# A message-passing layer on one core: panels written out, y tiles prefetched in the last panel, layer-norm statistics in PSUM

**Profile.** The page is one execution under the profiler, slowest core; times in us unless marked ns, Lnnn a source line. Parts: engine busy times, 40 slices in busy tenths (PEclk is TensorE's granted clock), DMA queues, the critical chain, the costliest instruction groups (busy, mean ns, idle before and its releaser), DMA issues.

```text
span 1862.6 us, 32900 instructions
## 1 busy us (share of the span) xinstructions
PE 1738.9 (93%) x8448; PEld 1494.0 (80%) x8448; DVE 1319.2 (71%) x2306; ACT 1306.5 (70%) x4152; POOL 1307.9 (70%) x1030
## 2 busy tenths in 40 slices
PE   4887999999999999999999999999999999999766
PEld 3666888878887888878888788878888788887655
DVE  6996777767776777767777677767777677776556
ACT  4666777767777777767777677767777677775333
POOL 3565777767777777767777677767777677775332
PEclk9999999999999999999999999999999999999789
DMA  9987998889898888979899798979988898998462
GB/s 267 290 243 198 266 257 231 258 229 251 234 270 241 218 258 249 271 195 269 239 268 237 223 269 231 260 212 267 242 251 257 214 257 243 261 265 224 122 174 80
DMA packets 308265, 441.87 MB, mean 237 GB/s; under 512 B 12384, under 2 KB 164192, under 8 KB 308064
## 3 DMA queue, kind: packets, MB, share of 16 engines
q1 hardware_dynamic: 291936, 423.14, 82.9%
q10 hardware_dynamic: 16128, 16.39, 2.8%
HBM read 422.97 MB, written 16.52 MB: 236 GB/s over the span
## 4 chain that ended last, share of the span: by engine, by line
PE 85%; DVE 7%; DMA 3%; issue 3%; SPq 1%; ACT 1%; ACTq 0%; DVEq 0%
PE out L443 12%; PE out L441 12%; PE out L442 11%; PE tr L359 11%; PE out2a L420 6%; PE out2a L423 6%; PE out2a L426 6%; PE out2b L420 6%; PE out2b L423 6%; PE out2b L426 6%; DMA squares<-in_adj 1%; DVE col_lo L797 1%; DMA acc<-y_rows 1%; PE proj L387 1%; DVE col_t L780 1%
## 5 line engine op out<-in xcount | busy, mean ns | idle before, releaser
L345 POOL TENSOR_TENSOR row_lo<-odd,row_hi 128x512 fp32r<-128x512 f32 x512 | 657.5, 1295 | 273.3 <-ACT row_hi L542 272.5
L345 POOL TENSOR_TENSOR row_lo<-even,row_hi 128x512 fp32r<-128x512 f32 x512 | 660.3, 1299 | 266.2 <-ACT row_hi L542 265.2
L553 ACT ACTIVATE col_hi<-tr 128x512 fp32r<-128x512 f32 x512 | 306.0, 598 | 424.0 <-PE tr L359 423.4
L359 PE MATMUL tr<-ident,even 128*128 128x128 f32 x2048 | 563.8, 276 | 35.6 <-issue 23.7
L797 DVE TENSOR_TENSOR col_lo<-col_t,col_hi 128x512 fp32r<-128x512 f32 x512 | 353.4, 690 | 223.2 <-ACT col_hi L553 223.2
L797 DVE TENSOR_TENSOR col_lo<-tr,col_hi 128x512 fp32r<-128x512 f32 x512 | 351.7, 687 | 208.8 <-ACT col_hi L553 186.2
L441 PE MATMUL out<-col_hi,h_hi 128*128 128x512 f32 x1024 | 451.6, 441 | 39.0 <-DVE col_lo L797 31.2
L359 PEld LDWEIGHTS tr<-ident,even 128*128 128x128 f32 x2048 | 411.1, 201 | 58.0 <-issue 36.3
L780 DVE STREAM_TRANSPOSE col_t<-squares 128x512 f32<-128x512 f32 x512 | 367.0, 717 | 95.8 <-DMA squares<-in_adj 59.3
L443 PE MATMUL out<-col_hi,h_lo 128*128 128x512 f32 x1024 | 409.8, 400 | 0.0
L442 PE MATMUL out<-col_lo,h_hi 128*128 128x512 f32 x1024 | 402.3, 393 | 0.0
(11 more groups left out here) (75 smaller groups left out, 1737.8 us busy)
## 6 DMA issues: line engine op xcount, KB each, us to landing
even<-in_adj SPq DMA_DIRECT2D x128, 1024.0 KB, 6.8
squares<-in_adj SPq DMA_DIRECT2D x256, 512.0 KB, 10.5
odd<-in_adj SPq DMA_DIRECT2D x128, 1024.0 KB, 13.2
rows<-in_x ACTq DMA_DIRECT2D x16, 256.0 KB, 3.3
hp_hi<-h_hi_rows SPq DMA_DIRECT2D x15, 256.0 KB, 12.9
hp_lo<-h_lo_rows SPq DMA_DIRECT2D x15, 256.0 KB, 12.3
y_rows<-rows ACTq DMA_DIRECT2D x15, 256.0 KB, 8.3
acc<-in_x SPq DMA_DIRECT2D x8, 256.0 KB, 9.7
```

The lines of the kernel that those rows point to most:

```text
L345: nc.gpsimd.tensor_tensor(row_lo[:, k % RING, :], row_tile(k), row_hi[:, k % RING, :].bitcast(F32), ALU.subtract).then_inc(row_lo_done, 1)
L359: return nc.tensor.transpose(tr[k // 2 % 2][:, P * t:P * t + P], source.rearrange("p (k c) -> p c k", c=Q)[:, tile, :], ident[:, :])
L553: nc.scalar.activation(col_hi[:, slot, :], source, ACT.Copy, accum_out=colsum[:, Q * c + tile, half:half + 1]).then_inc(col_hi_done, 1)
```

**Timings so far.**

| | before |
|---|---|
| time, median of 3 runs | 1870.96 us (1869.05 to 1875.66) |
| the profiled execution: its own time / its span | 1864.42 us / 1862.6 us |
| TensorE busy over the span | 1738.9 us (93%) |
| VectorE, ScalarE, GpSimd busy | 71%, 70%, 70% |
| first panel, 0 to 163 us: TensorE busy / VectorE busy / DMA share | 117.67 us / 139.29 us / 0.93 (251 GB/s) |
| first loop iteration, panels 1 and 2, 163 to 383 us: TensorE busy | 210.99 us of 220 |
| one loop iteration, panels 3 and 4, 383 to 597 us: TensorE busy / DMA share | 211.23 us of 214 / 0.89 (245 GB/s) |
| 380 to 390 us: TensorE busy / granted clock | 5.99 us of 10 / 0.83 |
| last panel, 1672 to 1850 us: TensorE busy / granted clock / DMA share | 135.37 us of 178 / 0.88 / 0.55 |
| after it, 1850 to 1863 us: TensorE busy | 7.91 us of 13 |
| bytes moved by DMA | 441.87 MB |
| GpSimd row_lo subtraction, 128x512, x1024 | 1295 and 1299 ns each |

**Task.**

```python
def _layernorm(x, axis=-1, eps=1e-05):
    m = jnp.mean(x, axis=axis, keepdims=True)
    v = jnp.var(x, axis=axis, keepdims=True)
    return (x - m) / jnp.sqrt(v + eps)

def _message(X, A, W):
    deg = jnp.sum(A, axis=1, keepdims=True)
    A_norm = A / jnp.where(deg > 0, deg, 1.0)
    return A_norm @ X @ W

# x (8192, 128), adj (8192, 8192), W_in and W_out (128, 128), all float32
h = jnp.maximum(_layernorm(x, axis=-1), 0.0)
x = x + _message(h, adj, W_in) + _message(h, adj.T, W_out)
```

**Modification.** The loops over panels are written out in Python, so that the instructions of all 16 panels stand one behind another. In the last panel y of chunk c is loaded to the hp_hi or hp_lo buffer 0, which that panel does not use, two chunks ahead of its turn; the projection of a chunk on TensorE moves from unit 2 to unit 0 of its block, its addition on VectorE from the following block to the same block, and its store from two blocks later to one block later. Chunk 11 leaves the tail. Of the layer norm, mean and variance, 1/std and the batch statistics lie in the PSUM bank `proj` instead of in `out1_sb` in SBUF, and the Newton step takes three operations instead of four.

```diff
@@ -67,7 +67,7 @@
     REGIONS = len(QUAD_REGIONS)
     QUAD_TILES = TILES // 2
     FINISHED_IN = {2: 0, 4: 2, 5: 1, 6: 4, 7: 3, 8: 6, 9: 5, 10: 8, 11: 7, 12: 10, 13: 9, 14: 12, 15: 11}
-    TAIL = (11, 13, 15)
+    TAIL = (13, 15)
     FINISH_ORDER = list(FINISHED_IN.values()) + [13, 15, 14]
     assert D == P and PANELS == BLOCKS and PAIRS % BUFS == 0 and UNITS % RING == 0
     assert sorted(FINISH_ORDER) == list(range(BLOCKS))
@@ -139,12 +139,6 @@
         hp_lo = sb("hp_lo", [P, 2, Q, D], F32R)
         rows = sb("rows", [P, Q, D])
         out1_sb = sb("out1_sb", [P, BW])
-        mean_var = out1_sb[:, 0:2 * TILES].rearrange("p (t v) -> p t v", v=2)
-        var_eps = out1_sb[:, 2 * TILES:3 * TILES]
-        std = out1_sb[:, 3 * TILES:4 * TILES]
-        rstd = out1_sb[:, 4 * TILES:5 * TILES]
-        stats = out1_sb[:, 5 * TILES:5 * TILES + 12 * Q].rearrange("p (t v) -> p t v", v=6)
-        newton = out1_sb[:, 6 * TILES:6 * TILES + 4 * Q].rearrange("p (n t) -> p n t", n=2)
 
         row_deg, row_max, row_safe, row_rdeg = (sb(n, [P, Q]) for n in ("row_deg", "row_max", "row_safe", "row_rdeg"))
         col_max, col_safe, col_rdeg = (sb(n, [P, TILES]) for n in ("col_max", "col_safe", "col_rdeg"))
@@ -156,6 +150,15 @@
         out1 = pb("out1")
         proj = pb("proj")
         col_t = [pb("col_t0"), pb("col_t1")]
+
+
+        mean_var = proj[:, 0:2 * TILES].rearrange("p (t v) -> p t v", v=2)
+        var_eps = out1_sb[:, 0:TILES]
+        std = out1_sb[:, TILES:2 * TILES]
+        rstd = proj[:, 4 * TILES:5 * TILES]
+        stats = proj[:, 5 * TILES:5 * TILES + 12 * Q].rearrange("p (t v) -> p t v", v=6)
+        newton = out1_sb[:, 2 * TILES:2 * TILES + 2 * Q]
+        newton_rstd = proj[:, 6 * TILES:6 * TILES + 2 * Q]
 
 
         x_loaded = [sem(f"x_loaded{g}") for g in range(len(X_GROUPS))]
@@ -221,13 +224,17 @@
 
             return 2 * (k // PAIR) + k % 2, k % PAIR // 2
 
-        def chunk_tile(c):
+        def y_tile(c):
 
             if c == BLOCKS - 2:
                 return rows[:, :, :]
             if c in TAIL:
                 return even[:, 0, TAIL.index(c), :].rearrange("p (q d) -> p q d", d=D)
-            return x_sb[:, place(c):place(c) + Q, :]
+            return (hp_hi if plain(c) else hp_lo)[:, 0].bitcast(F32)
+
+        def out_tile(c):
+
+            return rows[:, :, :] if c == BLOCKS - 2 else x_sb[:, place(c):place(c) + Q, :]
 
         def y_sem(c):
@@ -325,9 +332,8 @@
             store_h(BLOCKS - 1)
             sp.wait_ge(h_stored, 16 * 2 * (BLOCKS // 2 + Q * BLOCKS // 2))
             load_hp(1, 1)
-            with sp.Fori(0, LAST // 2) as i:
-                load_pairs(2 * i + 1, 0)
-                load_pairs(2 * i + 2, 1)
+            for p in range(1, LAST):
+                load_pairs(p, (p + 1) % 2)
             load_pairs(LAST, None)
@@ -346,7 +352,7 @@
                                             ALU.subtract).then_inc(row_lo_done, 1)
 
             split_units(0)
-            with pool.Fori(1, PANELS) as p:
+            for p in range(1, PANELS):
                 split_units(p)
@@ -395,7 +401,7 @@
                     b, q, slot = k // Q, k % Q, k % RING
                     if k == Q and not first:
                         project_panel(p - 1)
-                    if q == 2 and last and b in FINISHED_IN:
+                    if q == 0 and last and b in FINISHED_IN:
                         project_chunk(FINISHED_IN[b])
                     ahead = k + AHEAD
                     transposes = k % 2 == 0 and not (last and ahead >= UNITS)
@@ -450,9 +456,8 @@
                 transpose(0, t)
             transpose(0, Q - 1).then_inc(transposed, 1)
             multiply_units(0)
-            with pe.Fori(0, LAST // 2) as i:
-                multiply_units(2 * i + 1, 1, i + 1)
-                multiply_units(2 * i + 2, 0, i + 1)
+            for p in range(1, LAST):
+                multiply_units(p, p % 2, (p + 1) // 2)
             multiply_units(LAST, 1, PANELS // 2, last=True)
             project_chunk(BLOCKS - 3, col_t[0])
             project_chunk(BLOCKS - 1, tr[0])
@@ -477,24 +482,26 @@
                 if c in TAIL:
                     act.wait_ge(transposed, HALF * LAST + Q * (PAIRS - 1))
                     act.wait_ge(row_lo_done, UNITS * LAST + PAIR * (PAIRS - 2) + Q)
+                elif c >= 2:
+                    act.wait_ge(cols_added, FINISH_ORDER.index(c - 2) + 1)
                 else:
-                    act.wait_ge(cols_projected, FINISH_ORDER.index(c) + 1)
+                    act.wait_ge(row_used, UNITS * LAST)
                 act.wait_ge(y_stored, 16 * (LAST if block_of(c) == LAST - 1 else LAST - 1))
                 if plain(c):
-                    act.dma_start(flat(chunk_tile(c)), panel_rows(y_rows, block_of(c))).then_inc(y_sem(c), 16)
+                    act.dma_start(flat(y_tile(c)), panel_rows(y_rows, block_of(c))).then_inc(y_sem(c), 16)
                 else:
                     for a in range(Q):
-                        act.dma_start(chunk_tile(c)[S * a:S * a + S], quad_rows(y_rows, c, a)
+                        act.dma_start(y_tile(c)[S * a:S * a + S], quad_rows(y_rows, c, a)
                                       ).then_inc(y_sem(c), 16)
 
             def store_out(c):
 
                 act.wait_ge(cols_added, FINISH_ORDER.index(c) + 1)
                 if plain(c):
-                    act.dma_start(panel_rows(out, block_of(c)), flat(chunk_tile(c))).then_inc(out_stored, 16)
+                    act.dma_start(panel_rows(out, block_of(c)), flat(out_tile(c))).then_inc(out_stored, 16)
                 else:
                     for a in range(Q):
-                        act.dma_start(quad_rows(out, c, a), chunk_tile(c)[S * a:S * a + S]).then_inc(out_stored, 16)
+                        act.dma_start(quad_rows(out, c, a), out_tile(c)[S * a:S * a + S]).then_inc(out_stored, 16)
 
             def store_last():
@@ -568,11 +575,14 @@
                         if b == 5 and q == 0:
                             load_rows(p)
                     if last:
+                        if b == 0 and q == 2:
+                            load_y(0)
+                            load_y(1)
                         if b - 1 in FINISHED_IN and q == 1:
-                            load_y(FINISHED_IN[b - 1])
-                        if b - 2 in FINISHED_IN and q == 2:
-                            store_out(FINISHED_IN[b - 2])
-                        if b == BLOCKS - 1 and q == 3:
+                            store_out(FINISHED_IN[b - 1])
+                            if FINISHED_IN[b - 1] + 2 < BLOCKS - 3:
+                                load_y(FINISHED_IN[b - 1] + 2)
+                        if b == BLOCKS - 1 and q == 2:
                             for c in TAIL:
                                 load_y(c)
@@ -583,12 +593,11 @@
             high_half_h(1)
             load_rows(0)
             split_units(0, 0)
-            with act.Fori(0, LAST // 2) as i:
-                split_units(2 * i + 1, 1)
-                split_units(2 * i + 2, 0)
+            for p in range(1, LAST):
+                split_units(p, p % 2)
             split_units(LAST, 1, last=True)
             copy_out1(LAST)
-            store_out(FINISHED_IN[BLOCKS - 2])
+            store_out(FINISHED_IN[BLOCKS - 1])
             for c in TAIL:
                 store_out(c)
             store_last()
@@ -598,7 +607,7 @@
         @block.vector
         def _(dve):
 
-            STATS, NORM = 2 * Q + 2 * Q, 5
+            STATS, NORM = 2 * Q + 2 * Q, 4
             def tiles_of(j):
                 return slice(2 * Q * j, 2 * Q * j + 2 * Q)
@@ -625,20 +634,18 @@
             def inverse(j, step):
 
 
-                a, b = newton[:, 0, :], newton[:, 1, :]
                 if step == 0:
                     dve.wait_ge(std_done, j + 1)
                     op = nc.vector.reciprocal(rstd[:, tiles_of(j)], std[:, tiles_of(j)])
                 else:
                     dve.wait_ge(norm_step, NORM * j + step)
+                r = rstd[:, tiles_of(j)]
                 if step == 1:
-                    op = nc.vector.tensor_tensor(a, rstd[:, tiles_of(j)], rstd[:, tiles_of(j)], ALU.mult)
+                    op = nc.vector.scalar_tensor_tensor(newton, var_eps[:, tiles_of(j)], -0.5, r, ALU.mult, ALU.mult)
                 if step == 2:
-                    op = nc.vector.tensor_tensor(b, a, var_eps[:, tiles_of(j)], ALU.mult)
+                    op = nc.vector.tensor_tensor(newton, newton, r, ALU.mult)
                 if step == 3:
-                    op = nc.vector.tensor_scalar(a, b, -0.5, 1.5, ALU.mult, ALU.add)
-                if step == 4:
-                    op = nc.vector.tensor_tensor(b, rstd[:, tiles_of(j)], a, ALU.mult)
+                    op = nc.vector.scalar_tensor_tensor(newton_rstd, newton, 1.5, r, ALU.add, ALU.mult)
                 op.then_inc(norm_step, 1)
 
             def normalise(c):
@@ -647,7 +654,7 @@
                 for q in range(Q):
                     t = Q * c + q
```

(32 more changed lines are left out.)

**After the run.** Faster: a run takes 4.2% less time than it did.

The changed kernel takes 1792.97 us (median of 4 runs, 1789.14 to 1796.04), the kernel before in the same comparison 1871.89 us (1869.05 to 1875.66). The ratio is 0.9576, with an interval of 0.955 to 0.9602: 79 us less.

The account below looks back on a forecast made before the run. TensorE was taken to bound the kernel except in three places: loop edges, last panel and first panel. Their gains, 34 + 36 + 14 = 84 us, led to a predicted 1787 us, range 1768 to 1812 us.

Parts of the forecast that it names:

- the first two: Six loop edges of TensorE, 34 us less, and the last panel's waits for VectorE's additions, 36 us less.
- The third: First panel: VectorE's tiny 128x8 operations shrink with an operand in PSUM; about 24 us leave VectorE, 14 us counted.
- no loop edges: TensorE at six loop edges: 4.0 us idle plus 1.7 us low clock each, absent when written out; 34 us less.
- The feared price of written-out code: All panels: code fetched on queues shared with data; 8 us stall per panel, ending about 1900 us; chance of slower 0.03.
- the order of the last panel: Last panel: addition over before the next projection, y there; 178 us falls to some 142 us, 36 us less.
- the first panel: First panel, VectorE-bound (139 of 163 us busy): about 24 us leave VectorE, 14 us counted, DMA share already 0.93.

**Why the prediction came out right, and where a term was wrong.**

The time of 1793 us lies 6 us above the 1787 us that I had forecast, and in the range. The forecast was a sum of three gains, 34 + 36 + 14 = 84 us. The mechanism and the size of the first two were right: they are the main cause, and alone they measured 32 and 38 us. The third was mis-sized: alone it measured 3.8 us. That the total of 79 us is so near 84 is in part luck, because some 5 us of it show in none of the three parts alone.

**Main cause, first half: no loop edges.** The sum took 34 us for six edges of the hardware loop, 4.0 us of idle TensorE and 1.7 us of low clock each (the granted clock of 0.83 over 10 us is a mix of the full 2.4 GHz and the lower level of 1.2 GHz, to which it fell behind the idle stretch). Panels 1 to 14 became 34.3 us shorter in the trace (a round of the loop with two of them, which I had put at 213.6 us, took 215.1 us on average; written out, two mostly take 209.1); with the panels written out alone the kernel took 1840.13 us, 32 us less than 1871.83. With the loop put back for TensorE alone the changed kernel took 33.9 us more, with six gaps of 23.7 us in total and a granted clock of 0.83 behind the one looked at. So it is TensorE's own way round the loop that idles it, and not a wait for another engine. The Trainium skill, in "Runtime: NRT & Kernel Launch", section "Instruction fetch mechanics", says that fetching is sequential and that a taken branch to a target outside the current window has to load its page first; the trace agrees in that a gap appears at each edge and none in written-out code, but no row here shows the fetch itself.

**The feared price of written-out code did not come.** I had named a stall of 8 us per panel from fetching all the way on busy queues as the strongest way to a slower end. Panels 2 to 14 take 104.4 to 105.4 us each, with TensorE busy for 1509.01 of 1511 us between 169 and 1680 us at 251 GB/s of data. The instruction queues carried 1.76 MB (1.11 + 0.65) where the looped kernel had 2.34 MB (1.38 + 0.96), so writing it out cost no traffic. With the loop put back for TensorE alone, the first of the two queues carried 1.38 MB again and the second 0.65. I read this as the loop's code being fetched anew on every round.

**Main cause, second half: the order of the last panel.** The sum took 36 us; the trace shows 34.4 us less for the panel (180.8 to 146.4) and 2.7 us more behind it, and this part alone made 1833.79 us, 38 us less. In the four traces with the old order the last panel took 180.8 to 189.8 us, in the four with the new one 144.7 to 147.0. The wait of TensorE's projections for VectorE's additions fell from 41.9 to 1.6 us. I had given the credit to the new order and to y being there, without parting them. With the y tiles loaded ahead but the order as it was, the kernel took 1871.44 against 1873.89 us, and the wait was still 44.5 us. The mechanism is the one bank for the projections: the next one may not start before the last has been added, and the addition stood one unit further on in VectorE's program than the projection in TensorE's (I had written three units; from unit 2 to unit 3 of the same block it is one, and one was enough). While TensorE stood still it made no transposes: around one such wait of 3.06 us ScalarE then sat idle for 5.51 us until the next transpose came, and TensorE's own matmuls behind the wait took 0.78 us instead of 0.40 to 0.48. The granted clock over the last panel was 0.88 and is 0.99 now. With the addition in the unit before the next projection, TensorE no longer stops. The panel that is left is about as I had estimated: 146 us against 142. Whether the new order would do without the early loads of y was not tried.

**The term that failed: the first panel.** I had said that 24 us would leave VectorE and that 14 of them would reach the end, with DMA's bandwidth as the limit of the rest. The end of the first panel came only 2.4 us sooner in the trace of the changed kernel, and 4.6 us sooner on average over all traces with and without this part. With the statistics alone in PSUM the median was 3.8 us lower, with an interval that still holds no change. Two steps of it were wrong:

- The tiny operations did shrink, from 32.6 to 4.9 us with the variance (0.15 to 0.16 us each, where they had taken 0.47 to 1.07). But the normalising of the same panel, which reads and writes SBUF as before, rose from 19.0 to 31.6 us. Its fastest case is unchanged (0.30 and 0.31 us), and four of them in a row now took 3.25 us at a place where GpSimd's subtractions ran back to back, and 1.10 us where GpSimd stood idle, as it did at the same place in the kernel before. Net 15 us left VectorE and not 24. The "GPSIMD Engine Reference" of the Trainium skill, section "Specifications", says that VectorE shares its SBUF interfaces with GpSimd for instructions in a two-port mode or with two SBUF inputs; the trace agrees for the tiny operations, which have at most one SBUF input now and no longer wait. That the wait moved to the next instruction of the kind is my reading; no run isolated it, and none took GpSimd's work away to show that it was the cause of the long durations.
- Bandwidth was not the limit at the end of the panel. In its middle it may have been: from 45 to 130 us VectorE's busy time fell from 84.83 to 77.65 us, while the DMA share rose from 1.00 to 1.05, and the last two groups of normalising operations began at 129.97 us instead of 138.05, 8 us sooner. But from 127 to 147 us DMA moved only 139 and 132 GB/s, and from 151 us on TensorE waited 4.7 us for the even tile and then 6.4 us for ScalarE's copy of out1, which stood behind work on the squares. The loads stood in SyncE's queue behind the last stores of h, which waited for VectorE. With the loads of the first two blocks issued ahead of these stores, and nothing else changed, the kernel took 1785.94 instead of 1792.97 us, and the panel's end came 12 us earlier. The average DMA share of 0.93 over the first panel, which I had read as a limit, hid this hole: the kernel before has it too, with 92 GB/s from 140 to 150 us. As the loads were not moved with the statistics in SBUF, it is not shown how much of the 12 us is the gain that had been lost and how much any kernel with these stores would have got.

The three parts run alone give 31.7 + 38.0 + 3.8 = 73.5 us, together they give 78.9. The 5.4 us between are not explained. The runs of the kernel before spread from 1863 to 1879 us, and in the trace with the statistics alone in PSUM the last panel, still in its old order, took 189.8 us against 180.8 before, which may have hidden some of what the first panel gained.

**What to carry to other kernels.**

A stall by program order is not cured by bringing the data sooner: ask which instruction of which engine frees the buffer, and count at which unit of that engine's program it stands. A hardware loop can have a price at its edge: here, with some thousand matmuls in its body, it cost TensorE about 6 us on each round, so where the bounding engine is otherwise full, look at the edge and try the loop written out. Before a freed microsecond is counted, read what comes next in time, above all a queue that holds stores waiting for a slow engine in front of loads that could already run, and read the DMA share in short stretches and not as one average.

**What was not expected of the hardware.**

- An edge of the loop costs the same in both looped kernels: TensorE's idle of 3.97 us, then a granted clock of 0.83 over 10 us, with one engine looping or with five (one edge of each was looked at; the six waits add up to 23.7 us in both). ScalarE and VectorE were idle for 5.50 and 5.59 us at the same edge of the kernel before.
- The looped kernel moved more instruction bytes (2.34 MB) than the written-out one (1.76 MB).
- With a per-partition scalar in PSUM and the tensors in SBUF, the 128x128 normalising operation still took up to 1.50 us where its fastest took 0.31 us, and the long ones ran beside GpSimd's subtractions. A scalar in PSUM did not keep it from slowing down there, where tensor operands in PSUM went with tiny operations of 0.15 us.
